# Loading x as eight transfers of four tiles over all 128 partitions

## The chip, the cores and the metric

The kernel runs on one core of a Trainium2 chip. The metric is the time of one execution in device microseconds (us); lower is better. A run's time is a little longer than the span of its trace, which goes from the first profiled instruction to the last.

## What is computed

The reference is a graph layer followed by a mixture of experts, on x of 4096 rows by 128 columns and an int32 adjacency matrix adj of 4096 by 4096:

```python
def _L0_gnn_ref(x, adj, weight, bias):
    a = adj.astype(x.dtype)
    deg = jnp.sum(a, axis=1, keepdims=True)
    x1 = a @ x / deg
    return jnp.concatenate([x1, x], axis=1) @ weight + bias

x = x + _L0_gnn_ref(_layernorm(x, axis=-1), adj, L0_gnn_weight, L0_gnn_bias)
x = x + _L0_ffn_ref(_layernorm(x, axis=-1)[None], ...)[0]
# ffn: routing from the column means (softmax, rescaling, softmax, the two largest of eight experts),
# for these two experts gelu(x @ W1 + b1) @ W2 + b2, weighted sum, plus its input, layer norm
```

## The kernel before

The 4096 rows are worked as 32 tiles of 128 rows. Every tile spreads over the whole table: tile t = 4 b + e holds, on partition 32 q + a, row 1024 q + 128 b + 4 a + e. One partition therefore holds for each b four neighbouring rows of x, 2 KB in one piece in memory. `x_res` keeps x in this layout, 32 tiles of 128 columns on each partition.

Opening stage. SP's queue and ACT's queue each issue four transfers of x (`load_x`, L213). A transfer fills 32 partitions (one q) with 16 tiles (half h). The four transfers of a half count up one semaphore, `x_in[h]`; SP brings q = 0 and 1, ACT q = 2 and 3. ACT's queue issues the graph weights `wg` ahead of them, and SP's queue four small parameter loads behind them. On this come, in eight groups g of four tiles:

- DVE: `stats1(g)` (L426 bn_stats, L429 bn_aggr), all eight groups, with the scaling of the weights between groups 0 and 2; then `own_and_low_y(g)` (L480, L482) with a turn of half an adjacency tile (L460) after each group.
- PE: `turn_x(g)` (L694, four transposes) and `linear(g)` (L704). `linear(g)` waits from g = 2 on for `own_and_low_y(g - 2)`. In program order, `turn_x(g + 2)` stands behind `linear(g)`.
- POOL: the reciprocal deviations (`first_deviations`, L344, L346), between them the issues of adjacency tiles 4 to 7, then the bias, with tiles 8 to 11.

Main stage. All 32 adjacency tiles are brought by POOL's DMA queue, cast from int32 to one byte on the way. A whole tile is four issues of 128 KB landed (L321), each for 32 partitions; the last three tiles are cut into eight, eight and sixteen issues (L317). There are 16 landing slots, tiles 0 to 3 are issued at the very start, and tile i + 12 is issued by POOL after the deviation of tile i of the main stage, which needs tile i aggregated. DVE turns a landed tile (L460), PE aggregates it (`aggregate`, L725: 32 products), and DVE, POOL and PE finish and normalise the tile behind it. PE begins `aggregate(0)` when the last `own_and_low_y` is done.

Closing stage. After the last tile come the routing and the two experts (L781 to L811), the last layer norm, and 32 stores of one tile each on SP's queue (L240). A store writes `out_t`, whose view is

```python
out_t = out.rearrange("(q b a e) f -> b e q a f", q=Q, a=L, e=E4)
```

so that a store goes from 128 partitions of one row each to 4 blocks of 32 rows.

The queues of SP, ACT and POOL are called q1, q10 and q0 in the rows. The 16 DMA engines of the core serve all three.

Of the kernel before, what the change touches and what calls it, by code (L numbers as in the profile page):

```python
# [17 lines left out]
def gnn_moe_kernel(nc, x, adj, gnn_weight, gnn_bias, Wr, br, W1, b1, W2, b2, gamma, beta, out):  # L18
# [4 lines left out]
    Q, L = 4, 32  # L23
    N, D = x.shape
    E, _, F = W1.shape
    T = N // P
# [8 lines left out]
    NF = T // TC  # L35
# [2 lines left out]
    HALVED = T - 3  # L38
    E4 = 4
    SLOTS = 16  # L40
    TURNS = 8
    DW = 2 * D + 1
    FILL, WARM = 10, 21

    with ExitStack() as ctx:
# [3 lines left out]
        def sem(name):  # L49
            return ctx.enter_context(nc.semaphore(name))  # L50

        adj_home = [sb(f"adj_home{s}", [P, 2, Q, QS], F8) for s in range(SLOTS // 2)]
        adj_8 = [adj_home[s // 2][:, s % 2, :, :] for s in range(SLOTS)]
        turned_home = [sb(f"turned_home{s}", [P, 2, T // E4, P, E4], F8) for s in range(TURNS // 2)]
        adj_t = [turned_home[s // 2][:, s % 2, :, :, :] for s in range(TURNS)]
        y_parts = sb("y_parts", [P, T, DW], F16)
        x_res = sb("x_res", [P, T, D])
# [40 lines left out]

        was_8 = [adj_home[s][:, :, :, :].rearrange("p h m s -> p (h m s)").bitcast(F32) for s in range(SLOTS // 2)]
        was_turned = [turned_home[s][:, :, :, :, :].rearrange("p h b r e -> p (h b r e)").bitcast(F32) for s in range(2)]  # L100
# [29 lines left out]
            c = (j % 2) * 2 * D + part * D  # L130
            return home[:, c:c + D]

        x_in = [sem(f"x_in{h}") for h in range(2)]
        wg_in = sem("wg_in")
        weights_in = sem("weights_in")
        half_in = [sem(f"half_in{k}") for k in range(2)]
# [5 lines left out]
        norm_in = sem("norm_in")  # L142
        adj_in = [sem(f"adj_in{s}") for s in range(SLOTS)]
        pool_step = sem("pool_step")
# [58 lines left out]
        result_done = sem("result_done")  # L203
        stored = [[sem(f"stored{s}_{h}") for h in range(2)] for s in range(2)]

        x_q = x.rearrange("(q h b a e) f -> h q a b (e f)", q=Q, h=2, a=L, e=E4)
        out_t = out.rearrange("(q b a e) f -> b e q a f", q=Q, a=L, e=E4)
        adj_v = adj.rearrange("(m b c e) (q s) -> b e q c m s", m=Q, c=L, e=E4, q=Q)

        block = ctx.enter_context(nc.Block())  # L210

        def load_x(queue, h, q):
            queue.dma_start(x_res[L * q:L * q + L, h * T // 2:(h + 1) * T // 2, :], x_q[h, q]).then_inc(x_in[h], 16)  # L213

        @block.sync
        def _(sp):
            for h in range(2):
                for q in range(2):
                    load_x(sp, h, q)
            for dst, src in (  # L220
                    (bg_all[:, :], gnn_bias.partition_broadcast(P)),
                    (wr[:, :], Wr),
                    (br_all[:, :], br.partition_broadcast(P)),
                    (b1_rows[:, :], b1.rearrange("e (c f) -> (e c) f", c=NC))):
                sp.dma_start(dst, src).then_inc(weights_in, 16)

            sp.wait_ge(last_in[Q - 1], 16 * Q)
            sp.wait_ge(turned, 2 * (T - SLOTS + 4))
            sp.dma_start(w1_all.rearrange("d (e f) -> d e f", e=E), W1.rearrange("e d f -> d e f"))\
              .then_inc(w1_in, 16)  # L230
            sp.dma_start(w2_all, W2.rearrange("e (c f) d -> f (e c) d", c=NC)).then_inc(w2_in, 16)
            sp.wait_ge(turned, 2 * (T - SLOTS + 6))
            sp.dma_start(b2_all, b2.rearrange("e d -> (e d)").partition_broadcast(P)).then_inc(b2_in, 16)
            sp.dma_start(beta_all[:, :], beta.partition_broadcast(P)).then_inc(norm_in, 16)
            sp.dma_start(gamma_all[:, :], gamma.partition_broadcast(P)).then_inc(norm_in, 16)
            for p in range(2 * NF):
                s, h = p // 2 % 2, p % 2
                for t in range(2):
                    sp.wait_ge(result_done, 2 * p + t + 1)
                    sp.dma_start(out_t[(2 * p + t) // E4, (2 * p + t) % E4], result[s][h][:, t, :]).then_inc(stored[s][h], 16)  # L240
            for s in range(2):
                for h in range(2):
                    sp.wait_ge(stored[s][h], 16 * NF)

        @block.scalar
        def _(act):
            act.dma_start(wg[:, :, :], gnn_weight.rearrange("(h f) o -> f h o", h=2)).then_inc(wg_in, 16)
            for h in range(2):
                for q in range(2, Q):
                    load_x(act, h, q)  # L250

            def copy_xt(g):
                act.wait_ge(xt_done, g + 1)
                if g >= 2:
                    act.wait_ge(lin_done, TC * (g - 1))
                act.activation(x_turned[g % 2], p_turn[g % 2][:, :], ACT.Copy).then_inc(xt_copied, 1)

            def high_y(g):
                act.wait_ge(rstd1_done, g + 1)
                for t in range(TC * g, TC * g + TC):  # L260
                    act.wait_ge(lin_done, t // 2 * 2 + 2)
                    act.activation(y_parts[:, t, 0:D], p_lin(t, 0), ACT.Copy, scale=rstd1[:, t:t + 1])\  # L262
                       .then_inc(y_hi_done, 1)

            def keep_high(g):
                act.wait_ge(xnt_done, TC * g + TC)
                act.activation(xn_hi[:, g * FW:(g + 1) * FW], p_turn[g % 2][:, :], ACT.Copy,  # L267
                               accum_out=col_sum[:, g:g + 1]).then_inc(xnt_copied, 1)

            copy_xt(0)  # L270
            for g in range(1, NF + 1):
                if g < NF:
                    copy_xt(g)
                high_y(g - 1)
            for g in range(NF - 1):
                keep_high(g)
            act.wait_ge(exp_asked, 1)
            act.activation(route[:, EXP_1, :], p_logit, ACT.Exp, bias=route[:, NEG_MAX_1, 0:1],
                           accum_out=route[:, SUM_1, 0:1]).then_inc(exp_done, 1)
            act.wait_ge(exp_asked, 2)  # L280
            act.activation(route[:, EXP_2, :], route[:, TOP, :], ACT.Exp, bias=route[:, NEG_MAX_2, 0:1],
                           scale=route[:, INV_SUM_1, 0:1], accum_out=route[:, SUM_2, 0:1]).then_inc(exp_done, 1)

            act.activation(route[:, UNREAD, 0:1], neg_half[:, 0:1], ACT.Gelu)
            act.wait_ge(xnt_done, T)
            act.activation(xn_hi[:, (NF - 1) * FW:NF * FW], p_turn[(NF - 1) % 2][:, :], ACT.Copy).then_inc(xnt_copied, 1)

            for f in range(NF - 1):
                for k in range(HC):
                    if f == 0 and k % NC == 0:  # L290
                        act.wait_ge(b1_ready, k // NC + 1)
                    act.wait_ge(hid_mm_done, HC * f + k + 1)
                    if k == 0 and f >= 2:
                        act.wait_ge(y_mm_done, TC * f - TC)
                    act.activation(hid[f % 2][k], bank[k][:, :], ACT.Gelu,  # L295
                                   bias=b1_sel[:, k // NC, k % NC:k % NC + 1]).then_inc(gelu_done, 1)
            f = NF - 1
            act.wait_ge(y_mm_done, TC * f - TC)
            for h in range(2):
                part = slice(h * FW // 2, (h + 1) * FW // 2)  # L300
                for k in range(HC):
                    act.wait_ge(hid_mm_done, HC * f + HC * h + k + 1)
                    act.activation(hid[f % 2][k][:, part], bank[k][:, part], ACT.Gelu,
                                   bias=b1_sel[:, k // NC, k % NC:k % NC + 1]).then_inc(gelu_done, 1)
# [117 lines left out]
        @block.vector  # L422
        def _(dve):
            def stats1(g):
                for t in range(TC * g, TC * g + TC):
                    dve.bn_stats(bn6[:, t, :], x_res[:, t, :]).then_inc(bn1_done, 1)  # L426
                for t in range(TC * g, TC * g + TC):
                    dve.wait_ge(bn1_done, t + 1)
                    dve.bn_aggr(mv1[:, t, :], bn6[:, t, :]).then_inc(stats1_done, 1)  # L429
# [4 lines left out]
                              p_wmean, ALU.subtract).then_inc(wc_done, 1)  # L434
            dve.wait_ge(wc_done, 1)
            dve.tensor_tensor(w_squared, wg[:, 0, :], wg[:, 0, :], ALU.mult).then_inc(wsq_done, 1)
            dve.wait_ge(x_in[0], 16 * Q)
            stats1(0)
            dve.wait_ge(wsq_summed, 1)
            dve.reduce_max(scale_32[:, 0:1], p_wsq, AX.X).then_inc(chain, 1)  # L440
# [9 lines left out]
            dve.wait_ge(chain, 3)  # L450
            dve.tensor_scalar(wg[:, 0, :], wg[:, 0, :], scale_32[:, 0:1], None, ALU.mult).then_inc(w_scaled, 1)
            for g in range(2, NF):
                if g == NF // 2:
                    dve.wait_ge(x_in[1], 16 * Q)
                stats1(g)

            def turn_columns(i, c0, c1):
# [224 lines left out]
        def _(pe):  # L682
# [3 lines left out]
              .then_inc(wmean_done, 1)  # L686

            def turn_x(g):
                if g % (NF // 2) == 0:
                    pe.wait_ge(x_in[g // (NF // 2)], 16 * Q)  # L690
                if g >= 2:
                    pe.wait_ge(xt_copied, g - 1)
                for j in range(TC):
                    mm = pe.transpose(p_turn[g % 2][:, j * P:j * P + P], x_res[:, TC * g + j, :], ident[:, :])  # L694
                mm.then_inc(xt_done, 1)
# [162 lines left out]
```

## Time and profile before

| | us |
|---|---|
| median of 3 runs | 243.73 |
| the 3 runs | 243.4, 243.73, 245.58 |
| profiled execution, its own time | 243.85 |
| its span in the trace | 242.0 |
| PE busy in the span | 202.2 |
| DVE busy | 164.5 |
| POOL busy | 162.8 |
| ACT busy | 44.8 |

The table is read from the slowest and only core. The share of an engine is an average over the three stages, so the rows further down are taken by stage. "DMA share" is the mean busy share of the 16 DMA engines; it can stand above 1 where the records of packets on one engine overlap.

### The profile page before, as it was taken

The page shows a single profiled execution, that of the slowest core. Times are in us where ns is not written, and L with a number is a line of the kernel's source. Part 1 is how long each engine was busy: PE and PEld are TensorE (multiplying, and loading weights), DVE is VectorE, ACT ScalarE, POOL GpSimd, SP SyncE. Part 2 cuts the span into 40 slices and gives each one's busy share as a digit, 9 for nine tenths or more (in the row PEclk, how much of TensorE's full clock was granted, in tenths as well). Part 3 has the DMA queues.
Part 4 walks back from the last instruction along what each step waited for, and adds up shares of the span by engine and source line. Part 5 has one row for each costly group of instructions (what it writes and reads, how often), then busy time and mean ns, then how long its engine had stood idle before and what let it go on. Part 6 is the DMA issues. An engine that isn't in the chain of part 4 may idle for free.

```text
span 242.0 us, 4537 instructions
## 1 busy us (share of the span) xinstructions
PE 202.2 (84%) x1564; PEld 174.0 (72%) x1564; DVE 164.5 (68%) x572; ACT 44.8 (19%) x98; POOL 162.8 (67%) x301
## 2 busy tenths in 40 slices
PE   1276984999999999999887688789989999999960
PEld 0155763788888888888665566667777999999950
DVE  0399999147677777556545556478557599988892
ACT  2024662000001010000100100010109444444410
POOL 7879999999977878764899611113113977776631
PEclk9999999799999999999999999999999999999995
DMA  7999999999999999999999999999795011111121
GB/s 167 230 125 106 105 105 108 104 105 107 105 105 103 105 107 104 106 107 105 105 105 104 107 104 105 104 101 98 50 293 163 3 34 47 43 43 47 33 61 48
DMA packets 29446, 24.23 MB, mean 100 GB/s; under 512 B 5088, under 2 KB 27760, under 8 KB 29424
## 3 DMA queue, kind: packets, MB, share of 16 engines
q0 software_dynamic: 21312, 16.79, 76.2%
q1 hardware_dynamic: 7264, 5.98, 8.6%
q10 hardware_dynamic: 848, 1.18, 1.6%
q8 instruction: 12, 0.20, 0.3%
q14 instruction: 10, 0.08, 0.1%
HBM read 72.17 MB, written 2.10 MB: 307 GB/s over the span
## 4 chain that ended last, share of the span: by engine, by line
DMA 35%; PE 33%; DVE 17%; POOL 8%; issue 3%; DVEq 1%; ACTq 0%; POOLq 0%; ACT 0%
DMA adj_home<-in_adj_dram 31%; PE bank L725 13%; PE bank L811 10%; POOL adj_home L317 7%; DMA x_res<-in_x_dram 4%; DVE y_parts L480 3%; DVE x_res L482 3%; PE bank L781 3%; PE bank L782 3%; DVE turned_home L460 2%; PE bank L784 2%; DVE bn L426 2%; DVE adj_home L663 1%; POOL rstd L372 1%; DVE mv L429 1%
## 5 line engine op out<-in xcount | busy, mean ns | idle before, releaser
L725 PE MATMUL bank<-y_parts,turned_home 128*128 128x257 f16 x1024 | 121.1, 276 | 15.3 <-DVE turned_home L460 11.7
L725 PEld LDWEIGHTS bank<-y_parts,turned_home 128*128 128x128 fp8e4 x1024 | 100.2, 99 | 33.3 <-issue 13.4
L321 POOL DMA_DIRECT2D adj_home<-in_adj_dram x116 | 64.1, 562 | 1.0 <-POOLq L846 0.9
L460 DVE STREAM_TRANSPOSE turned_home<-adj_home 128x512 uint32<-128x512 uint32 (+1 forms) x66 | 45.1, 683 | 27.5 <-DMA adj_home<-in_adj_dram 27.5
L370 POOL TENSOR_TENSOR var<-mv,eps_const 128x1 f32<-128x1 f32 x32 | 6.2, 194 | 45.9 <-DVE mv L510 45.8
L811 PEld LDWEIGHTS bank<-adj_home,turned_home 128*128 128x128 f32 x256 | 30.4, 192 | 0.9
L811 PE MATMUL bank<-adj_home,turned_home 128*128 128x128 f32 x256 | 30.7, 275 | 0.0
L267 ACT ACTIVATE xn_hi<-bank 128x512 fp32r<-128x512 f32 x7 | 4.2, 598 | 128.7 <-PE bank L734 128.7
L295 ACT ACTIVATE turned_home<-bank,b_sel 128x512 f32<-128x512 f32 x28 | 18.6, 689 | 20.2 <-PE bank L784 19.7
L704 PE MATMUL bank<-wg,xs 128*128 128x256 f32 x64 | 17.3, 418 | 5.4 <-DVE x_res L482 3.9
L372 POOL TENSOR_TENSOR rstd<-var,neg_half 128x1 f32<-128x1 f32 x32 | 17.8, 557 | 2.5
L704 PEld LDWEIGHTS bank<-wg,xs 128*128 128x128 f32 x64 | 12.6, 207 | 8.8 <-issue 5.3
L663 DVE SCALAR_TENSOR_TENSOR adj_home<-adj_home,rstd,x_res 128x128 f32<-128x128 f32 x32 | 17.0, 570 | 0.4 <-POOL rstd L404 0.4
L317 POOL DMA_DIRECT2D adj_home<-in_adj_dram x32 | 17.3, 550 | 0.0
L491 DVE RECIPROCAL rdeg<-bank 128x1 f32<-128x1 f32 x32 | 4.7, 148 | 18.2 <-PE bank L725 18.2
L494 DVE SCALAR_TENSOR_TENSOR x_res<-bank,rdeg,x_res 128x128 f32<-128x128 f32 x32 | 11.2, 350 | 3.3
L396 POOL TENSOR_TENSOR adj_home<-xs,b_sel 128x512 f32<-128x512 f32 x8 | 10.4, 1298 | 3.6 <-DVE b_sel L635 3.6
L402 POOL TENSOR_TENSOR var<-mv,eps_const 128x2 f32<-128x2 f32 x16 | 3.2, 199 | 13.6 <-DVE mv L651 13.6
L262 ACT ACTIVATE y_parts<-bank,rstd 128x128 f16<-128x128 f32 x32 | 10.1, 366 | 12.2 <-PE bank L704 12.2
L781 PE MATMUL bank<-xn_hi,w_hi 128*128 128x512 f32 x28 | 11.9, 425 | 0.3 <-DVE w_hi L616 0.3
L404 POOL TENSOR_TENSOR rstd<-var,neg_half 128x2 f32<-128x2 f32 x16 | 11.2, 699 | 1.3
L515 DVE TENSOR_SCALAR xs<-x_res,mv,rstd 128x128 f32<-128x128 f32 x32 | 10.6, 331 | 1.7 <-POOL rstd L372 1.7
(107 smaller groups left out, 233.2 us busy)
## 6 DMA issues: line engine op xcount, KB each, us to landing
adj_home<-in_adj_dram POOLq DMA_DIRECT2D x116, 128.0 KB, 25.3
out_dram<-adj_home SPq DMA_DIRECT2D x32, 64.0 KB
x_res<-in_x_dram SPq DMA_DIRECT2D x4, 256.0 KB, 6.3
x_res<-in_x_dram ACTq DMA_DIRECT2D x4, 256.0 KB, 10.0
adj_home<-in_adj_dram POOLq DMA_DIRECT2D x16, 64.0 KB, 41.8
adj_home<-in_L_ffn_W_dram SPq DMA_DIRECT2D x1, 1024.0 KB, 5.6
adj_home<-in_adj_dram POOLq DMA_DIRECT2D x16, 32.0 KB, 40.0
adj_home<-in_L_ffn_b_dram SPq DMA_DIRECT2D x1, 512.0 KB, 9.0
```

The costliest lines, as they stand in the source:

```text
L295: act.activation(hid[f % 2][k], bank[k][:, :], ACT.Gelu, bias=b1_sel[:, k // NC, k % NC:k % NC + 1]).then_inc(gelu_done, 1)
L317: pool.dma_start(adj_8[s][L * q:L * q + L, :, k * cols:k * cols + cols], adj_v[i // E4, i % E4, q][:, :, k * cols:k * cols + cols]).then_i ...
L321: pool.dma_start(adj_8[s][L * q:L * q + L, :, :], adj_v[i // E4, i % E4, q]).then_inc(adj_in[s], 16)
L372: pool.tensor_tensor(rstd2[:, i:i + 1], var2[:, :], neg_half[:, 0:1], ALU.pow).then_inc(rstd2_done, 1)
L404: pool.tensor_tensor(rstd3[h][:, :], var3[h][:, :], neg_half[:, 0:2], ALU.pow)\
L460: dve.transpose(adj_t[i % TURNS][:, c0 // P:c1 // P, :, :].rearrange("p b r e -> p b (r e)").bitcast(U32) .rearrange("p b (m c) -> p m b c ...
L494: dve.scalar_tensor_tensor(x_res[:, i, :], p_agg[i % 4][:, 0:D], rdeg[:, i % 2:i % 2 + 1], x_res[:, i, :], ALU.mult, ALU.add).then_inc(hi_ ...
L663: dve.scalar_tensor_tensor(result[f % 2][h][:, t, :], centred[h][:, t, :], rstd3[h][:, t:t + 1], x_res[:, f * TC + 2 * h + t, :], ALU.mult ...
L704: pe.matmul(home[:, (j % 2) * 2 * D:(j % 2 + 1) * 2 * D], x_turned[g % 2][:, j * P:j * P + P], wg[:, :, :].rearrange("p h o -> p (h o)"), ...
L725: mm = pe.matmul(p_agg[i % 4], adj_t[i % TURNS][:, t // E4, :, t % E4], y_parts[:, t, :], start=(t == 0), stop=(t == T - 1))
L781: pe.matmul(bank[k][:, :], w1_hi[:, ks], xn_hi[:, cols], start=True, stop=False)
L811: mm = pe.matmul(p_y[s][h][:, t % 2 * P:t % 2 * P + P], hid[s][k][:, t * P:t * P + P], w2_sel[:, k, :], start=(k == 0), stop=(k == HC - 1))
```

## The change

x is cut the other way: eight transfers, each of four tiles (one b) over all 128 partitions, each with a semaphore of its own. SP's queue issues b = 0, 2, 4, 6 and ACT's queue b = 1, 3, 5, 7. `stats1(g)` and `turn_x(g)` wait for the transfer of their own group. The number of bytes, the number of transfers, the bytes of each (256 KB) and the 2 KB pieces stay; so do all arithmetic and its order.

```diff
+    NX = 8
-        x_in = [sem(f"x_in{h}") for h in range(2)]
+        x_in = [sem(f"x_in{b}") for b in range(NX)]
-        x_q = x.rearrange("(q h b a e) f -> h q a b (e f)", q=Q, h=2, a=L, e=E4)
+        x_b = x.rearrange("(q b a e) f -> b q a (e f)", q=Q, a=L, e=E4)
-        def load_x(queue, h, q):
-            queue.dma_start(x_res[L * q:L * q + L, h * T // 2:(h + 1) * T // 2, :], x_q[h, q]).then_inc(x_in[h], 16)
+        def load_x(queue, b):
+            tiles = T // NX
+            queue.dma_start(x_res[:, b * tiles:(b + 1) * tiles, :], x_b[b]).then_inc(x_in[b], 16)
         @block.sync
-            for h in range(2):
-                for q in range(2):
-                    load_x(sp, h, q)
+            for b in range(0, NX, 2):
+                load_x(sp, b)
         @block.scalar
-            for h in range(2):
-                for q in range(2, Q):
-                    load_x(act, h, q)
+            for b in range(1, NX, 2):
+                load_x(act, b)
         # DVE
             def stats1(g):
+                if g * NX % NF == 0:
+                    dve.wait_ge(x_in[g * NX // NF], 16)
-            dve.wait_ge(x_in[0], 16 * Q)
             stats1(0)
-                if g == NF // 2:
-                    dve.wait_ge(x_in[1], 16 * Q)
         # PE
             def turn_x(g):
-                if g % (NF // 2) == 0:
-                    pe.wait_ge(x_in[g // (NF // 2)], 16 * Q)
+                if g * NX % NF == 0:
+                    pe.wait_ge(x_in[g * NX // NF], 16)
```

SP's queue at the program's start. The shapes are those of the side in the core's memory; in memory outside it a load of before reads 32 by 4 pieces of 512 numbers, and one of now 4 by 32 pieces. Before:

```order
L213 DMA x_res<-in_x_dram 32x4x512 x4
L225 DMA bg_all<-in_L_gnn_bias_dram 128x128
L225 DMA wr<-in_L_ffn_Wr_dram 128x8
L225 DMA br_all<-in_L_ffn_br_dram 128x8
L225 DMA b_rows<-in_L_ffn_b_dram 16x128
```

Now:

```order
L215 DMA x_res<-in_x_dram 128x1x512 x4
L226 DMA bg_all<-in_L_gnn_bias_dram 128x128
L226 DMA wr<-in_L_ffn_Wr_dram 128x8
L226 DMA br_all<-in_L_ffn_br_dram 128x8
L226 DMA b_rows<-in_L_ffn_b_dram 16x128
```

The place in the queue is the same; the shape of the four loads is another.

DVE in the opening stage, from the third group's statistics on (bn and mv are the statistics of x). Before:

```order
L426 BN_STATS bn<-x_res 128x6 x4
L429 BN_AGGR mv<-bn 128x2 [waits bn1_done] x4
L426 BN_STATS bn<-x_res 128x6 x4
L429 BN_AGGR mv<-bn 128x2 [waits bn1_done] x4
L426 BN_STATS bn<-x_res 128x6 [waits x_in1]
L426 BN_STATS bn<-x_res 128x6 x3
L429 BN_AGGR mv<-bn 128x2 [waits bn1_done] x4
```

Now:

```order
L428 BN_STATS bn<-x_res 128x6 [waits x_in2]
L428 BN_STATS bn<-x_res 128x6 x3
L431 BN_AGGR mv<-bn 128x2 [waits bn1_done] x4
L428 BN_STATS bn<-x_res 128x6 [waits x_in3]
L428 BN_STATS bn<-x_res 128x6 x3
L431 BN_AGGR mv<-bn 128x2 [waits bn1_done] x4
L428 BN_STATS bn<-x_res 128x6 [waits x_in4]
L428 BN_STATS bn<-x_res 128x6 x3
L431 BN_AGGR mv<-bn 128x2 [waits bn1_done] x4
```

No instruction moved; each group's first bn_stats now waits for its own transfer. `turn_x` on PE has its waits in the same way.

## Rows read from the trace of the kernel before

**Rows 1.** The page: busy shares in 40 slices of the span.

```profile
PE   1276984999999999999887688789989999999960
...
DMA  7999999999999999999999999999795011111121
GB/s 167 230 125 106 105 105 108 104 105 107 105 105 103 105 107 104 106 107 105 105 105 104 107 104 105 104 101 98 50 293 163 3 34 47 43 43 47 33 61 48
```

**Rows 2.** The chain in order of time: start us, us, what.

```profile
1.74 9.13 DMA x_res<-in_x_dram
...
14.77 0.78 DVE bn L426 x4
15.55 0.28 DVE mv L429 x4
...
21.16 0.33 DVE x_res L482
...
41.14 0.27 DVE y_parts L480
41.41 0.34 issue
41.76 8.98 PE bank L725 x64
...
65.61 3.60 PE bank L725 x32
69.31 3.61 PE bank L725 x32
73.22 0.35 DVE x_res L494
...
134.73 39.73 DMA adj_home<-in_adj_dram
...
174.48 0.46 DVE turned_home L460
174.99 1.09 PE bank L725 x8
```

**Rows 3.** Waits from 45 to 180 us: who for whom, total, times, longest.

```profile
DVE turned_home L460 <- DMA adj_home<-in_adj_dram: 27.5, 18, 2.4
...
PE bank L725 <- DVE turned_home L460: 11.7, 11, 1.6
```

**Rows 4.** The page: packets, MB and time of each DMA queue.

```profile
q0 software_dynamic: 21312, 16.79, 76.2%
```

**Rows 5.** DMA of 18 to 60 us: packets of q0, busy digits of 40 slices.

```profile
DMA  9999999999999999999999999999999999999999
...
q0 software_dynamic: 4807, 4.38, 111.7%
```

**Rows 6.** DMA of 0 to 21 us: queues (packets, MB, share), then issues.

```profile
q0 software_dynamic: 1247, 1.15, 59.1%
q1 hardware_dynamic: 1040, 1.13, 21.4%
q10 hardware_dynamic: 848, 1.18, 18.9%
...
x_res<-in_x_dram SPq DMA_DIRECT2D x4, 256.0 KB, 6.3
```

**Rows 7.** DMA of 186 to 242 us: the queue and issues of the stores.

```profile
q1 hardware_dynamic: 4224, 2.10, 13.1%
...
out_dram<-adj_home SPq DMA_DIRECT2D x32, 64.0 KB
```

**Rows 8.** DMA of 230.5 to 231.9 us, two stores: busy tenths, GB/s, queue.

```profile
DMA  3223232222222223222322222222222222222211
GB/s 88 73 73 102 59 102 73 88 88 88 88 88 88 88 88 88 88 88 59 102 73 88 88 88 88 88 88 88 88 88 88 88 88 88 88 88 88 73 59 44
...
q1 hardware_dynamic: 236, 0.12, 28.1%
```

**Rows 9.** DMA of 6 to 10 us: the three queues side by side.

```profile
q0 software_dynamic: 217, 0.20, 54.5%
q1 hardware_dynamic: 209, 0.40, 30.8%
q10 hardware_dynamic: 176, 0.33, 21.8%
```

**Rows 10.** DMA of 0 to 5.5 us: packets of the queues.

```profile
q1 hardware_dynamic: 291, 0.53, 38.4%
q10 hardware_dynamic: 396, 0.37, 30.7%
q0 software_dynamic: 7, 0.01, 1.4%
```

**Rows 11.** Stretch of 178 to 180 us (weights): busy by engine, clock, DMA share, GB/s.

```profile
178.00:180.00 2.00, 1.61 (x14) 1.50 (x15) 0.69 (x4) 0.00 (x0) 0.55 (x1) 1.00 1.09 360
```

**Rows 12.** Opening stage in order of time, DVE: start us, us, engine, line, operation.

```profile
6.70 0.29 DVE L436 TENSOR_TENSOR xs<-wg 128x128 f32<-128x128 f32 x1
10.89 0.87 DVE L426 BATCH_NORM_STATS2 bn<-x_res 128x6 f32<-128x128 f32 x4 [3.90 <-DMA x_res<-in_x_dram]
```

**Rows 13.** The issues of x on line L213: starts, and time to landing.

```profile
L213 ACTq DMA_DIRECT2D x_res<-in_x_dram x4: 452/472/522, 1.2 to 2.7; - x4
...
DMA to landing us min/median/max: 3.8/8.5/12.9
```

## The prediction

> **What bounds the kernel now.** I read first the busy shares by slice [rows 1]: from the second slice to the 28th the DMA engines stand at 9 tenths and move a steady 105 GB/s, while PE has gaps. Then the chain in order of time [rows 2]: it starts with 9.13 us of waiting for x, goes over DVE's opening work to the first aggregation at 41.76, runs along PE at 3.7 us a tile (65.61 to 69.31), and from there to 174.46 hangs on the adjacency transfers; the last of them was issued at 134.73 and took 39.73 us to land. The waits say the same [rows 3]: DVE's turns wait 27.5 us for adjacency tiles in 18 pieces, PE's aggregation 11.7 us for these turns. So two things compete for the first 175 us: the opening stage, which releases PE at 41.76, and the stream, whose last piece lands at 174.46. PE starts late and catches up by some 73 us; after that only the stream counts. What follows the last piece takes 242.0 - 174.5 = 67.5 us and is not touched.
>
> **What the change promises.** Group 0 could start on 256 KB rather than on half of x, so DVE, which now begins its statistics at 10.89 after 3.90 us of waiting [rows 12], would begin earlier. Even if all of this came true it would move PE's start at 41.76, which the stream covers: PE has caught up about 100 us before the last landing (73 against 174.46). The gain in the end is nothing. What can move the end is the engine time that x takes from the adjacency stream, and this depends on how a transfer is dealt to the 16 engines.
>
> **How a transfer is dealt.** Count the packets. q0 has 21312 in 148 issues, 144 each [rows 4]: 128 pieces of data and 16 more. On ACT's queue [rows 6] 848 packets are the 256 pieces of 512 B of wg, 4 x 128 pieces of 2 KB of x, and 80 more, again 16 for each of the 5 transfers. The stores are different [rows 7]: 4224 packets for 32 stores are 132 each, 128 pieces and only 4 more. SP's 1040 are made up alike: 4 x 128 of x, 3 x 128 and 16 of the four parameters, and 8 x 16. I read the small packets as one per engine that takes part: 16 for the loads, 4 for the stores. The strip of two stores bears this out [rows 8]: the engines stand at 2 to 3 tenths for the whole time, never more, and the share of 28.1% is a quarter of the 111.7% that the same measure gives when all 16 are at work [rows 5]. What sets a store apart is its view: 128 partitions on one side, 4 blocks of 32 rows on the other. The loads counted above, which leave 16, have at least 16 as the outermost count on both sides. The new x load has 128 partitions on one side and q = 4 blocks of 32 pieces on the other: the store's form with its sides exchanged. So I take it that each of the eight x transfers runs on four engines, 32 pieces on each, where it ran on sixteen with 8 on each.
>
> The Trainium skill, page "DMA: Bandwidth & Descriptors", section "Why a DMA increments its semaphore by 16 and not by 1", states such a rule: the engine count is the largest number up to 16 that divides the slowest dimension of both sides, and SP's and ACT's transfers take the lowest-numbered ones. By that rule, the stores' 4 and the loads' 16 of this trace agree, the new loads get 4, and both queues get the same four; that is also what the sum below uses.
>
> Which four engines a transfer gets no row shows; ACT has no transfer of the store's form. Nothing in the two queues' transfers differs, so I take the same four for both.
>
> **The sum.** On each of the four engines the x pieces rise from 8 x 8 = 64 to 8 x 32 = 256, by 192; on the other twelve they fall by 64. Every adjacency issue has 8 pieces on every one of the 16 engines and is complete with the last of them, so the stream is as late as its latest engine. Those four are never idle before (9s throughout), so each us of extra x work delays their last adjacency piece by as much.
>
> Price of a 2 KB piece: the stores' four engines move 88 GB/s [rows 8], 22 GB/s each, which is 93 ns for 2 KB. The weights' loads move 360 GB/s on 16 engines [rows 11], 91 ns. In the very stretch where x and adjacency share engines [rows 9] an adjacency piece costs 157 ns (4807 x 128/144 = 4273 pieces in 42 us on 16 engines, [rows 5]); 217 x 128/144 = 193 of them take 30.3 of the 64 engine-us, and the 342 x pieces share the other 33.7, 98 ns each. As an upper end I charge all time of q1 and q10 up to 21 us (40.3% of 16 x 21 = 135 engine-us, small loads and wg with it) to the 1024 pieces of x: 132 ns. I take 93 ns, the row with four engines at work. The delay is 192 x 0.093 = 17.9 us (17.5 to 25.3). The last piece lands at 192.4 instead of 174.5.
>
> **Is it covered by anything, and does the opening stage stay in front?** The engines seem to take one piece from each queue in turn: 193 adjacency, 186 and 156 x pieces in the same 4 us [rows 9]. A turn costs 157 + 93 + 93 = 343 ns. By 5.5 us each engine has served 16 pieces of q1 and 7 of q10 [rows 10]; on the four, 112 and 121 remain. SP's last x lands at 5.5 + 112 x 0.343 = 43.9, ACT's nine turns of 0.25 later at 46.2, with receipt about 47. Before, all of x was there by 2.7 + 12.9 = 15.6 at the latest [rows 13]. DVE waits for it in `stats1(7)` with all of `own_and_low_y` and the first eight turns queued behind the wait; PE waits in `turn_x`, with `linear` behind it, and POOL in `first_deviations`, with adjacency tiles 4 to 7 behind it. Statistics of the last group (0.78 + 0.28 = 1.06 us, [rows 2]) end near 48; the second DVE part takes the 20.25 us it took before (21.16 to 41.41); PE starts aggregating at 68.7, 26.9 later. At the pace of [rows 2] aggregation 7, which ended at 72.9, ends at 99.8, and number 30, 23 tiles on at 3.70, at 184.9. That is 7.5 us before the last landing at 192.4. So PE again catches up, though only just, and the stream sets the end. POOL's issues must not run dry on the four engines: tiles 4, 5, 6 go out near 25, 36 and 45, while the four have finished 3 tiles at 40 and 11 at about 86, and tile 12 goes out near 75, behind aggregation 0.
>
> Forecast: 243.85 + 17.9 = 261.7. The profiled execution stands 0.12 above the median of 243.73, so the same number serves for the median. The closing stage, its weights and its stores keep their times.
>
> **Rivals.**
> - *All 16 engines are used after all* (the count follows the side in the core's memory, where the new load has 128). Then x costs the stream what it does now and only the opening stage is earlier: it is not slower. Statistics could begin at 7.0, behind DVE's weight squares [rows 12], but the last x arrives near 15.6 as before, DVE's second part starts near 17 instead of 21.2, PE at about 38. The stream's end stays: 243.8, the side on which my forecast would be wrong in sign. For it speaks that no transfer of exactly this form is in the trace; against it the stores, whose side in the core's memory has 128 too. The Trainium skill, page "SBUF — State Buffer", section "Door 1: The DMA port swizzle", says that a single transfer reaches all 16 ports only if it spans all 128 partitions, which speaks for this change; no row here isolates it, since 32-partition x loads already keep the 16 engines at 9 tenths.
> - *SP and ACT get different fours.* Each engine of the eight then has 128 pieces, 64 more than now: 64 x 0.093 = 6.0, giving 249.8.
> - *The four engines catch up.* If the stream's pace is not each engine's own but a common limit, twelve idle engines would leave room to the four. The end then comes from the late PE: aggregation 31 ends at 184.9 + 3.7 = 188.6 instead of 176.1, which gives 243.85 + 12.5 = 256.4. Against it: x and adjacency in turn cost the sum of their own prices.
>
> **How the numbers follow.** About 1% is what a measurement of this kernel can tell from no change. Same four engines, stream sets the end: 0.78, 261.7, within 259 to 267 for the price of a piece. Catching up: 0.08, 256.4. Different fours: 0.06, 249.8. All sixteen: 0.08, 243.8. The range 255 to 267 holds the first two but for their tails. Slower by over 1%: 0.92; within 1%: 0.07, the sixteen-engine case; faster 0.01.
>
> **What would show it.** In the changed kernel's trace: ACT's queue has 256 + 512 + 16 + 4 x 4 = 800 packets instead of 848. x arrives in pairs some 10 us apart, the last near 47, and DVE's statistics wait four or five times. The first aggregation starts near 69. The four engines can't be told apart there, but from about 25 us to 45 the DMA share should dip below 9 tenths, as twelve engines have finished tiles 0 to 3 and wait for POOL. The last adjacency turn starts near 192, and from there to the end 67.5 us remain. The prediction is wrong if there are 848 packets, or if x is complete before 20 us.

## The result, and the profile after

The changed kernel takes 260.82 us (median of 6 runs, 260.16 to 261.77) against 243.95 us (6 runs, 243.15 to 245.58): a ratio of 1.0684 with a 95% interval of 1.0647 to 1.072. It is slower by 16.9 us; 261.7 was forecast. The profiled execution took 260.39 us with a span of 258.6.

The page of the changed kernel, against [rows 1]: busy shares in 40 slices of 6.5 us, and the DMA queues.

```profile
PE   1237100498599999999999997988898999999960
...
DMA  5999996999999999999999999999339001111111
GB/s 87 128 146 145 134 115 71 80 80 99 107 105 106 106 106 105 104 106 105 107 106 106 105 106 105 102 103 75 27 76 335 27 18 43 44 41 44 41 51 50
...
q0 software_dynamic: 21312, 16.79, 73.3%
q1 hardware_dynamic: 7216, 5.98, 7.8%
q10 hardware_dynamic: 800, 1.18, 1.3%
```

Read the queues first. ACT's queue has 800 packets instead of the 848 of [rows 6], the number that four transfers with 4 small packets each give. SP's has 48 fewer too. Bytes are the same. In the strip of GB/s the steady 105 that stood from the fourth slice on before is reached only at about 65 us. Up to 45 us x moves slowly beside the adjacency, and in slices 7 to 9 (39 to 58 us) only 71 to 80 GB/s move in all. In that time POOL issued adjacency tiles 6 to 9, one by one, at 40.45, 47.87, 52.55 and 58.18, with its work on the last of x between them.

The chain in order of time, against [rows 2]: start us, us, what.

```profile
3.80 41.48 DMA x_res<-in_x_dram
45.30 0.88 DVE bn L428 x4
...
67.62 7.35 PE bank L724 x64
75.13 10.89 PE bank L724 x96
86.13 3.60 PE bank L724 x32
...
155.63 35.24 DMA adj_home<-in_adj_dram
190.90 0.46 DVE turned_home L459
191.41 1.09 PE bank L724 x8
```

The chain's wait for x ended at 10.87 before (for the first half) and ends at 45.28 now (for the last transfer). PE starts aggregating at 67.62 instead of 41.76, and the last adjacency piece is turned at 190.90 instead of 174.48, 16.42 us later. From there to the end of the span it is 258.6 - 190.9 = 67.7 us, as against 67.5. So the whole loss stands ahead of the last turn. The last piece was also issued later, at 155.63 instead of 134.73, but it still took 35.24 us to land. It waited behind the pieces issued before it, so its late issue is not what made it late.

DVE's statistics, each with its idle time before it (the line of [rows 12] in the changed kernel, five of its groups):

```profile
6.93 0.88 DVE L428 BATCH_NORM_STATS2 bn<-x_res 128x6 f32<-128x128 f32 x4
...
16.26 0.87 DVE L428 BATCH_NORM_STATS2 bn<-x_res 128x6 f32<-128x128 f32 x4 [7.25 <-DMA x_res<-in_x_dram]
...
26.38 0.87 DVE L428 BATCH_NORM_STATS2 bn<-x_res 128x6 f32<-128x128 f32 x4 [7.17 <-DMA x_res<-in_x_dram]
...
36.56 0.88 DVE L428 BATCH_NORM_STATS2 bn<-x_res 128x6 f32<-128x128 f32 x4 [7.99 <-DMA x_res<-in_x_dram]
...
45.30 0.88 DVE L428 BATCH_NORM_STATS2 bn<-x_res 128x6 f32<-128x128 f32 x4 [6.55 <-DMA x_res<-in_x_dram]
```

The promise of the change is kept for one group: the first statistics run at 6.93 instead of 10.89. Then x arrives in steps of some 10 us. A step is 32 pieces from each of the queues of SP and ACT on each of the four engines, so 10.1 us are 316 ns for one piece of SP, one of ACT and what the adjacency gets beside them. If that is one adjacency piece of 157 ns, as the prediction read, some 80 ns are left for a piece of x; this is an estimate.

### The profile page after: what moved, and what is told of

The parts are those of the page before. It is cut to its first block, busy times and chain, and to the rows that moved or that the text cites. A ratio compares the mean times of both kernels' runs of the same rounds, so it can differ in the third digit from the quotient of the medians.

```text
span 258.6 us, 4542 instructions
## 1 busy us (share of the span) xinstructions
PE 201.3 (78%) x1564; PEld 174.5 (67%) x1564; DVE 165.0 (64%) x572; ACT 44.9 (17%) x98; POOL 162.6 (63%) x301
## 4 chain that ended last, share of the span: by engine, by line
PE 45%; DMA 30%; DVE 11%; POOL 7%; issue 2%; ACTq 1%; DVEq 1%; ACT 0%; POOLq 0%
PE bank L724 26%; DMA x_res<-in_x_dram 16%; DMA adj_home<-in_adj_dram 14%; PE bank L810 9%; POOL adj_home L317 6%; DVE y_parts L479 3%; PE bank L780 3%; PE bank L781 2%; DVE x_res L481 2%; PE bank L783 2%; PE bank L703 1%; DVE adj_home L662 1%; DVE turned_home L459 1%; ACTq L215 1%; PE bank L733 1%
## 5 line engine op out<-in xcount | busy, mean ns | idle before, releaser
L724 PE MATMUL bank<-y_parts,turned_home 128*128 128x257 f16 x1024 | 119.2, 274 | 8.4 <-DVE turned_home L459 5.0
L703 PE MATMUL bank<-wg,xs 128*128 128x256 f32 x64 | 19.0, 449 | 23.3 <-DVE x_res L481 22.5
L703 PEld LDWEIGHTS bank<-wg,xs 128*128 128x128 f32 x64 | 13.7, 225 | 26.6 <-issue 23.3
L428 DVE BATCH_NORM_STATS2 bn<-x_res 128x6 f32<-128x128 f32 x32 | 6.9, 281 | 29.1 <-DMA x_res<-in_x_dram 29.0
L693 PE MATMUL bank<-ident,x_res 128*128 128x128 f32 x32 | 6.0, 317 | 11.1 <-DMA x_res<-in_x_dram 11.1
L693 PEld LDWEIGHTS bank<-ident,x_res 128*128 128x128 f32 x32 | 4.6, 168 | 13.3 <-DMA x_res<-in_x_dram 12.5
L344 POOL TENSOR_SCALAR rstd<-mv 128x4 f32<-128x4 f32 x8 | 1.9, 236 | 18.3 <-DVE mv L431 18.3
```

What stands on the lines that cost most here:

```text
L703: pe.matmul(home[:, (j % 2) * 2 * D:(j % 2 + 1) * 2 * D], x_turned[g % 2][:, j * P:j * P + P], wg[:, :, :].rearrange("p h o -> p (h o)"), ...
L724: mm = pe.matmul(p_agg[i % 4], adj_t[i % TURNS][:, t // E4, :, t % E4], y_parts[:, t, :], start=(t == 0), stop=(t == T - 1))
```

## The experiments

Two things had got worse together, the adjacency stream (16.4 us late) and PE's start (25.9 us late), and two changes had been made together, the form of the transfers and the waits. The runs take these apart. The tables below give medians and ratios to the kernel before, run on the same chip.

| run | us | ratio, 95% interval |
|---|---|---|
| view of 128 pieces | 243.54 | 0.9961 (0.9919 to 1.0002) |
| by block | 245.78 | 1.0073 (1.0014 to 1.0133) |
| half dose | 252.13 | 1.0325 (1.0286 to 1.0363) |
| joined waits | 261.43 | 1.0724 (1.0661 to 1.0786) |

The kernel before took 244.72 us beside these four (14 runs, 242.6 to 246.77).

**View of 128 pieces.** One line of the changed kernel:

```diff
-x_b = x.rearrange("(q b a e) f -> b q a (e f)", q=Q, a=L, e=E4)
+x_b = x.rearrange("(p b e) f -> b p (e f)", p=P, e=E4)
```

> The changed kernel with one edit: the view of x in memory is 128 pieces with a stride of 16 KB instead of 4 blocks of 32 pieces, so both sides begin with 128. This gives other rows of x to each partition, so the output is not the reference's; bytes, pieces, queues, semaphores and waits are those of the changed kernel. Theory (a transfer is dealt to four engines because one side begins with 4): 848 packets on ACT's queue again, all of x there by about 16 us, last adjacency turn near 174.5, time 243.9 (243 to 245). Rival (the transfer over 128 partitions, the eight semaphores or the new order are what costs): stays near 260.8.

All of the loss is gone. The queues' rows of its page are those of before to the packet:

```profile
q1 hardware_dynamic: 7264, 5.98, 8.5%
q10 hardware_dynamic: 848, 1.18, 1.4%
```

The chain of this kernel, with PE's start and the last turn:

```profile
39.83 10.05 PE bank L724 x64
...
172.25 0.46 DVE turned_home L459
```

(The second row is the last turn that this chain passes; the last of all starts at 173.22.) Eight transfers over 128 partitions, their eight semaphores and their order are therefore harmless. What costs is that one side of the transfer begins with 4. Nothing but strides and counts in memory differs; that the pieces also lie elsewhere in memory is answered by the next run. PE began 1.9 us earlier than before, and the time didn't move by more than the measurement can tell: an earlier opening is worth nothing measurable here.

**By block.** `load_x` of the changed kernel:

```diff
-            queue.dma_start(x_res[:, b * tiles:(b + 1) * tiles, :], x_b[b]).then_inc(x_in[b], 16)
+            for q in range(Q):
+                queue.dma_start(x_res[L * q:L * q + L, b * tiles:(b + 1) * tiles, :], x_b[b, q]).then_inc(x_in[b], 16)
```

and waits for `16 * Q`.

> The changed kernel's grouping and waits kept (each group of four tiles has its own semaphore and wait), but each of the eight transfers cut into its four blocks: 32 transfers of 64 KB over 32 partitions, both sides beginning with 32. Theory: 16 engines each, 8 x 4 x 2 = 64 pieces of 2 KB per engine as before the change; the stream ends near 174.5, time 243.9, although PE starts aggregating some 3 us earlier than 41.8. Rival (an earlier opening is worth its gain): 240 to 241.

The large loss is gone here too, so the forms with 32 and with 128 on each side both escape it. The pieces lie at the same places in memory as in the changed kernel, so the places are not what costs. It isn't a gain: 0.7% slower, with the interval just off 1. PE started at 42.47, not near 39. The chain shows why: the last x transfer it hangs on was issued only at 10.68, as the last of sixteen on ACT's queue, and landed at 20.54:

```profile
10.68 9.86 DMA x_res<-in_x_dram
20.56 0.87 DVE bn L429 x4
...
42.47 8.98 PE bank L725 x64
```

So the rival, that an earlier opening is worth something, was not tested here, since the opening was no earlier; the view of 128 pieces tested it. The last turn began at 175.44, 0.96 us later than before. 32 transfers leave 384 more small packets than the eight of before (7456 and 1040 instead of 7264 and 848), 24 on each engine. They would have to cost 40 ns each to make up the 0.96 us; that they do was not shown. The three kernels without more pieces on the four engines have their last turn at 173.22, 174.48 and 175.44, so a microsecond or two between two traces may mean nothing.

**Half dose.** SP's four transfers as in the changed kernel, ACT's by block.

```diff
+            if b % 2 == 0:
+                queue.dma_start(x_res[:, b * tiles:(b + 1) * tiles, :], x_b[b]).then_inc(x_in[b], 16)
+                return
```

> SP's four transfers in the changed form (four engines), ACT's four cut by block (sixteen engines). Theory: both queues used the same four engines in the changed kernel, +192 pieces at 86 ns; now those four have 160 pieces instead of 64, +96, half the delay: last adjacency turn near 182.7, time 252.2. Rival (SP and ACT had different fours, so the full change was +64 pieces at 258 ns): +96 pieces give 24.8, time 268.7.

252.13, against 252.2 by the theory and 268.7 by the rival. The chain at its last turn:

```profile
144.56 37.18 DMA adj_home<-in_adj_dram
...
181.77 0.46 DVE turned_home L463
```

The delay of the last turn is 7.29 us for 96 more pieces (76 ns each) where the full change has 16.42 for 192 (86 ns). Half the pieces give 0.44 of the delay; the difference to 0.5 is 0.9 us and lies within that spread. Had the two queues used different fours, half the change would have put more pieces on an engine (96) than the whole (64) and cost more. It costs less, so SP's and ACT's transfers share the same four engines.

**Joined waits.** The changed kernel's transfers with the semaphores of before:

```diff
-            queue.dma_start(...).then_inc(x_in[b], 16)
+            queue.dma_start(...).then_inc(x_in[b // (NX // 2)], 16)
-                if g * NX % NF == 0:
-                    dve.wait_ge(x_in[g * NX // NF], 16)
+                if g % (NF // 2) == 0:
+                    dve.wait_ge(x_in[g // (NF // 2)], 16 * (NX // 2))
```

(PE's wait likewise.)

> The changed kernel's transfers with the waits of before: one semaphore per half of x, waited for whole. PE's start comes 3.2 us later (statistics of four groups instead of one behind the last landing), near 70.8. Theory: the last adjacency turn stays near 190.9 and the time at 260.8, since PE had 5.0 us of waiting left. Rival (the semaphores and waits are part of the cost): 2 us or more away from it.

261.43 is 0.6 us from the changed kernel; against the kernels before that ran beside them the two lost 16.7 and 16.9 us. PE started at 70.06, 2.44 us later than in the changed kernel, and the last turn began at 190.39. The waits row of this run, 42 to 200 us, says how much of a cover is left:

```profile
PE bank L724 <- DVE turned_home L459: 2.1, 2, 1.7
```

The changed kernel has 5.0 us in six such waits (below). So the semaphores are no measurable part of the cost, but with them PE starts so late that little of its slack is left.

The next two put each of the two consequences into a kernel without the other. The kernel before took 243.7 us beside them (7 runs, 243.27 to 245.42).

| run | us | ratio, 95% interval |
|---|---|---|
| extra pieces | 260.39 | 1.066 (1.061 to 1.071) |
| late start | 258.28 | 1.0568 (1.0516 to 1.0619) |
| two blocks (one run) | 291.63 | |

**Extra pieces.** On the kernel by block, behind the parameters on SP's queue:

```diff
+            for b in range(6):
+                sp.dma_start(was_8[6 + b // 4][:, b % 4 * FW:(b % 4 + 1) * FW], x_b[b]).then_inc(extra_in, 16)
             # POOL, load(i)
+                if i == 12:
+                    pool.wait_ge(extra_in, 16 * 6)
```

> x comes as in the run by block (sixteen engines), and behind the parameters SP issues six more transfers of x in the changed form into adjacency slots that are still free; they are read by nobody, and POOL waits for them before it fills these slots. That is 6 x 32 = 192 pieces of 2 KB more on four engines, the number that the change adds, without making x late. Theory (stream delay alone is enough): PE starts near 39, the last adjacency turn near 190.9, time 260.4 (259 to 262). Rival (the late x is the cause, extra engine time is covered): 244.

260.39, as the theory said, with x complete by about 20 us. DVE's last turn, and waits from 42 to 200 us:

```profile
190.23 0.45 DVE L466 STREAM_TRANSPOSE turned_home<-adj_home 128x256 uint32<-128x256 uint32 x1 [0.46 <-DMA adj_home<-in_adj_dram]
```

```profile
DVE turned_home L466 <- DMA adj_home<-in_adj_dram: 33.7, 21, 2.6
PE bank L731 <- DVE turned_home L466: 24.4, 16, 9.4
POOL adj_home L328 <- DMA adj_home<-in_x_dram: 16.3, 1, 16.3
DVE xs L521 <- POOL rstd L379: 15.5, 5, 13.7
```

PE started at 42.41, as by block and not near 39. Of its 24.4 us of waiting 15.0 are for the stream. The longest wait, 9.4 us from 62 to 71 us, comes from the run's own construction: POOL waited 16.3 us for the extra pieces ahead of tile 12 (to 67.39), DVE waited 13.7 of them for POOL's deviation, and PE for DVE's turn. PE caught up after it, as the stream set the end again. Nor did the DMA engines run dry meanwhile. Their shares from 0 to 80 us, in slices of 2 us:

```profile
DMA  0699999999999999999999999999999999999999
```

Four idle engines of sixteen would leave at most three quarters of the 112% that all give, a digit of 8. So 192 pieces of 2 KB on four engines, read by nobody, bring the time of the changed kernel with x in time. Against by block, from which this run differs by them, the last turn is 14.8 us later (190.23 and 175.44), 77 ns a piece.

**Late start.** The kernel before with one line ahead of DVE's second part:

```diff
+            dve.wait_ge(adj_in[6], 16 * Q)
             for g in range(NF):
                 own_and_low_y(g)
```

> The kernel before with one wait more: DVE's second part of the opening waits for adjacency tile 6, which lands near 45.4. The stream is untouched, only PE starts late, near 66.5 instead of 41.8. Theory (with a start this late PE no longer catches up before the stream ends): aggregation 31 would end 72.9 + 24.7 + 24 x 3.70 = 186.4 instead of 176.1, time 254.2 (252 to 256): in the changed kernel a second limit stands close behind the stream. Rival (PE's start is covered wherever it lies): 244.

PE's start came at 66.83, as meant, but the time is 258.28, four us above what was worked out and outside its range. The chain near the end shows one part:

```profile
177.79 3.61 PE bank L726 x32
...
181.42 0.18 DVE rdeg L492
...
183.10 0.61 DVE turned_home L460
...
183.75 1.97 PE bank L726 x16
185.72 0.22 PE bank L735 x2
185.94 3.61 PE bank L726 x32
```

At the last tiles DVE does the closing work of one tile (rdeg and what follows) ahead of the next tile's turn, and PE stands from 181.40 to 183.75. A sum of 3.70 us a tile leaves this out. Aggregation 31 ends at 189.55 instead of the 186.4 worked out, 13.5 later than before. Most of the other 1.1 of the 14.6 us over the kernel before stands right behind it, in the same chain:

```profile
193.52 3.55 PE bank L747 x21
197.07 0.43 PE bank L782
```

The 21 products of L747 are fill, whose results nobody reads, and the expert's first product (L782) stands behind them. Their whole group took 3.71 us here, at a granted clock of 0.65 (193.3 to 197.1 us), and 2.50 before, at 1.00, where they ended before the expert's weights were ready. From the end of aggregation 31 to the expert's first product are 7.52 us instead of 6.57. Why the clock fell just there isn't settled. The stream was not quite untouched either. The GB/s strip of its page:

```profile
GB/s 172 222 120 106 105 105 105 83 42 87 107 96 84 106 105 101 105 106 98 106 107 106 105 106 105 102 103 95 95 335 18 4 20 42 43 41 45 41 52 50
```

It falls to 42 in the ninth slice, because tiles 8 to 11 are issued behind the DVE part that was held back. Once PE had started, DVE waited for no adjacency tile in this run, though, so the end was PE's.

**Two blocks.** Each transfer of the changed kernel cut in two, of 64 partitions and 2 blocks.

```diff
+            for h in range(2):
+                queue.dma_start(x_res[2 * L * h:2 * L * h + 2 * L, b * tiles:(b + 1) * tiles, :], x_b[b, 2 * h:2 * h + 2])\
+                     .then_inc(x_in[b], 16)
```

> The changed kernel with each transfer cut into two of 64 partitions and 2 blocks of 32 pieces. Theory (the smaller outermost count sets the number of engines): 2 small packets per transfer, so ACT's queue has 256 + 512 + 16 + 8 x 2 = 800 packets, two engines carry all 512 pieces each, x is complete near 87 us, PE starts near 109 and sets the end: 297 (290 to 310). Rival (four engines is the least, or twice as many transfers make up for it): 260 to 265.

The queue row of its page, and three rows of its chain:

```profile
q10 hardware_dynamic: 800, 1.18, 1.1%
```

```profile
42.03 35.97 DMA x_res<-in_x_dram
78.02 0.87 DVE bn L430 x4
...
99.96 8.98 PE bank L726 x64
```

ACT's queue has eight x transfers here, so its 800 packets are 2 small ones for each; the changed kernel has the same total with 4 for each of four. x is complete at 78 us, PE starts at 99.96 (both 9 us ahead of what was worked out), and the time of 291.63 is inside the expected 290 to 310. The strip of DMA shares from 0 to 95 us has slices of 1 tenth between the full ones, as 2 of 16 engines at work alone would give:

```profile
DMA  1899999999511111179931111399711106999999
```

## Why the prediction was right, and where it missed

- **Four engines from the packet counts.** Right, and shown four ways: 800 packets in the changed kernel, the loss gone with a view that begins with 128 on both sides, half the loss with half the transfers, two engines with two blocks. By the rule that the prediction cites from the Trainium skill, page "DMA: Bandwidth & Descriptors", section "Why a DMA increments its semaphore by 16 and not by 1", the view of 128 pieces and by block get 16 engines, the changed kernel 4 and two blocks 2. The packets agree in each: 848, 1040, 800 and 800 on ACT's queue.
- **The same four for both queues.** It was argued from the likeness of the transfers; the half dose shows it.
- **Price of a piece.** 93 ns was taken from the stores. The last turn moved by 16.42 us over 192 pieces, 86 ns each; so this term of the sum, 17.9 us, was 1.5 too large, and the measured value lies below the lower end of 17.5 that was given for it. Both rows that it was drawn from, the stores with their pieces of 512 B (93) and the weights' loads (91), gave more than an x piece turned out to cost. The half dose gives 76 ns and the extra pieces 77; with the spread of the last turns these three prices can't be told apart. The upper end of 25.3 us would have given 269, which the stated range to 267 left out.
- **The opening.** Last x near 47 was forecast, 45.3 measured; PE's start 68.7 and 67.62.
- **The cover.** The 7.5 us compared aggregation 30 with the last landing. Like for like, aggregation 31 by PE's own pace was to end at 188.6 and by the stream at 192.4 + 1.6 = 194.0, 5.4 apart (1.6 is the last turn with the products behind it, 174.48 to 176.08 in [rows 2]). Measured: in the late start the third aggregation begins at 75.97 and aggregation 31 ends at 189.55; in the changed kernel the third begins at 75.13, so left to itself PE would end at about 188.7. It ended at 192.5. The cover was 3.8 us. That 188.7 agrees with 188.6 is luck in part: the stall of 2.35 us at the cut tiles was missing from the sum, and PE's start was 1.1 us earlier and its first two aggregations were faster than in it (7.35 us at a granted clock of 1.00, instead of 8.98 at 0.81). The waits of the changed kernel from 75 to 195 us, beside [rows 3], where they were 27.5 and 11.7:

```profile
DVE turned_home L459 <- DMA adj_home<-in_adj_dram: 10.3, 10, 2.6
...
PE bank L724 <- DVE turned_home L459: 5.0, 6, 1.7
```

- **The dip of the DMA share.** It was expected from 25 us on. The strip of the changed kernel from 0 to 60 us, in slices of 1.5 us:

```profile
DMA  0369999999999999999999999624999969999999
```

It falls only at 37.5 us. x came for the third group earlier than I had it, and POOL issued tiles 4, 5 and 6 at 20.6, 30.3 and 40.45 instead of near 25, 36 and 45.

- **The rivals.** Sixteen engines, different fours and catching up are ruled out by the 800 packets, the half dose and the extra pieces, in this order. PE's own path, which "the four engines catch up" priced at 12.5 us, cost 14.6 when it was measured alone in the late start. In the view of 128 pieces, transfers over all 128 partitions ran on 16 engines, did no harm and let DVE begin at 6.75, but 243.54 us can't be told from the kernel before. Of the 16 ports, for which the prediction cites the Trainium skill, page "SBUF — State Buffer", section "Door 1: The DMA port swizzle", no run here shows anything.

The change has two consequences of which each is enough for nearly the whole loss, and they don't add. The extra pieces alone give 260.39 (on the form by block, which takes 245.78 without them), the late PE alone 258.28, both together 260.82.

## What to carry to other kernels

Look at the outermost count on both sides of every transfer, the side in memory too: a 128-partition load whose memory view begins with 4 blocks ran on 4 of 16 engines, and the packets of a queue beyond its data pieces told the number. When such a transfer shares engines with a stream of which every tile needs all 16, charge the extra pieces on the few engines in full to the stream's end, as long as these engines never run dry; here each 2 KB piece cost 76 to 86 ns. And before counting a late start as covered, follow the catching up to the last, smallest tiles, where the order of work on another engine can hold it up.

## What was not expected of the hardware

The issue of a transfer can block its queue. Before, four issues on ACT took 452 to 522 ns each [rows 13]. In the changed kernel the rows of line L215 are:

```profile
L215 SPq DMA_DIRECT2D x_res<-in_x_dram x4: 539/652/848, 0.7 to 2.7; - x4
L215 ACTq DMA_DIRECT2D x_res<-in_x_dram x4: 541/990/8645, 1.2 to 3.8; - x4
```

The last one took 8.6 us, and SP's next load 9.96. ACT's table load therefore came at 12.48 instead of 3.25, and its first copy at 13.77. With two blocks, issues on SP and ACT took up to 10.1 us (rows of line L216 in that kernel):

```profile
L216 SPq DMA_DIRECT2D x_res<-in_x_dram x8: 524/5150/10104, 0.7 to 32.9; - x8
L216 ACTq DMA_DIRECT2D x_res<-in_x_dram x8: 512/4982/9772, 1.2 to 42.0; - x8
```

In the changed kernel it cost nothing that shows, since x was later still, but an engine that issues such a transfer ahead of its own work is held up by it.
